# Routed experts: gate and up products from hi and lo parts, and another order of the weight loads

**Profiler page.** One profiled execution on the slowest core, in us unless ns is written; L12 is line 12 of the kernel. 1 busy time (PEld: TensorE's weight loads), 2 busy tenths in 40 slices (PEclk: granted clock), 3 DMA queues, 4 the chain that ended last, 5 costly groups with the idle time before them and its releaser, 6 DMA issues. The chain is left out here.

```text
span 3523.7 us, 35905 instructions
## 1 busy us (share of the span) xinstructions
PE 2638.4 (75%) x10577; PEld 1670.9 (47%) x10577; DVE 2204.6 (63%) x2430; ACT 999.8 (28%) x1600; POOL 1071.8 (30%) x582
## 2 busy tenths in 40 slices
PE   7999366666666666667469779699999769369992
PEld 3444122222222222225345357589889657258881
DVE  5777599999999999996610053467667521211113
ACT  4444222222222222222011021355555221012220
POOL 1112475555555555550210010300000012233334
PEclk9999678888788888788779989799999879679996
DMA  3443755445544456525520145953251431356776
GB/s 137 162 157 126 250 160 150 134 141 190 168 159 146 134 150 188 175 95 179 219 106 24 56 172 203 268 143 71 62 125 51 174 113 46 117 202 240 243 242 230
DMA packets 252369, 537.85 MB, mean 153 GB/s; under 512 B 20564, under 2 KB 83300, under 8 KB 251588
## 3 DMA queue, kind: packets, MB, share of 16 engines
q1 hardware_dynamic: 240084, 494.68, 43.9%
q0 software_dynamic: 12144, 41.43, 3.1%
HBM read 376.46 MB, written 159.57 MB: 152 GB/s over the span
## 5 line engine op out<-in xcount | busy, mean ns | idle before, releaser
L672 PE MATMUL scan_ps_y<-scan_hc,scan_ident 128*128 128x512 f32 x1024 | 666.6, 786 | 397.5 <-DVE scan_hc L635 397.1
L611 DVE TENSOR_TENSOR_SCAN scan_h<-scan_decay,scan_inp 128x1024 f32<-128x1024 f32 x256 | 865.5, 3385 | 36.3 <-POOL scan_inp L596 36.3
L596 POOL TENSOR_TENSOR scan_inp<-scan_du,scan_b_bc 128x1024 f32<-128x1024 f32 x256 | 692.1, 2711 | 546.3 <-DVE scan_h L611 492.4
L672 PEld LDWEIGHTS scan_ps_y<-scan_hc,scan_ident 128*128 128x128 f32 x1024 | 212.8, 228 | 713.8 <-DVE scan_hc L635 543.1
L582 ACT ACTIVATE scan_decay<-scan_delta,scan_a_cur 128x1024 f32<-128x1024 f32 x256 | 293.7, 1148 | 889.2 <-DVE scan_h L611 889.2
L1398 PE MATMUL att_ps_o<-att_pT,att_v 128*128 128x128 f32 x2304 | 304.3, 278 | 0.0
L635 DVE TENSOR_TENSOR scan_hc<-scan_h,scan_ps_c 128x1024 f32<-128x1024 f32 x256 | 303.4, 1190 | 0.0
L1398 PEld LDWEIGHTS att_ps_o<-att_pT,att_v 128*128 128x128 f32 x2304 | 281.9, 194 | 1.3 <-issue 0.6
L1433 ACT ACTIVATE att_p<-att_sm,att_low 128x128 f32<-128x128 f32 (+7 forms) x256 | 198.8, 777 | 183.0 <-DVE att_low L1470 137.2
L1498 DVE COPY att_pT<-att_ps_t 128x512 f32<-128x512 f32 (+3 forms) x256 | 151.3, 591 | 128.0 <-PE att_ps_t L1384 125.4
L1470 DVE CUSTOM_DVE_ANT_0 att_sm<-att_ps_s,att_mask 128x128 f32<-128x128 f32 (+7 forms) x256 | 192.3, 751 | 48.1 <-PE att_ps_s L1371 47.9
(11 more groups left out here) (277 smaller groups left out, 4135.6 us busy)
## 6 DMA issues: line engine op xcount, KB each, us to landing
scan_b_bc<-s_b SPq DMA_DIRECT2D x256, 512.0 KB, 8.9
att_q<-s_q SPq DMA_DIRECT2D x32, 512.0 KB, 13.2
att_kT<-s_k SPq DMA_DIRECT2D x32, 512.0 KB, 14.8
s_xs<-att_zeros POOLq DMA_DIRECT2D x31, 512.0 KB, 12.1
moe_xs<-s_xs SPq DMA_DIRECT2D x31, 512.0 KB, 3.7
moe_wg<-in_wg SPq DMA_DIRECT2D x31, 512.0 KB, 3.9
moe_wu<-in_wu SPq DMA_DIRECT2D x31, 512.0 KB, 4.8
moe_wd<-in_wd SPq DMA_DIRECT2D x31, 512.0 KB, 5.5
```

What stands on the lines that cost most here:

```text
L596: nc.gpsimd.tensor_tensor(inp[:, n % R, :], du[:, b, :], b_bc[:, k, :], ALU.mult).then_inc(inp_ok, 1)
L611: nc.vector.tensor_tensor_scan(h[:, n % NH_, :], decay[:, n % R, :], inp[:, n % R, :], 0.0, ALU.mult, ALU.add).then_inc(scan_ok, 1)
L672: last = nc.tensor.matmul(ps_y[:, b, half * 512:half * 512 + 512], ident[:, :], hc[:, n % R, half * 512:half * 512 + 512], start=(n == 0), ...
```

**Starting point.**

| what | value |
|---|---|
| time, median of 3 (range) | 3526.39 us (3526.03 to 3532.5) |
| the profiled execution: span | 3523.7 us |
| TensorE busy over the span | 2638.4 us (75%) |
| stretch 3200 to 3300 us, all of it routed experts: TensorE busy | 98.64 us of 100 |
| same stretch: VectorE, ScalarE, GpSimd busy | 19.07, 28.40, 32.18 us |
| same stretch: granted TensorE clock, DMA share, rate | 1.00, 0.69, 243 GB/s |

**Computes.**

```python
def _swiglu(x, wg, wu, wd):
    return jax.nn.silu(x @ wg) * (x @ wu) @ wd
...
routed = jnp.zeros_like(x)
for e in range(E):        # E = 16, wg and wu: 512 x 256, wd: 256 x 512
    routed = routed + mask[..., e:e + 1] * _swiglu(x, wg[e], wu[e], wd[e])
```

**Patch.** The raw gate and up weights go into one tile `wgu`, which ScalarE and VectorE split into hi and lo parts; the turned x is written as hi (ScalarE) and lo (VectorE) straight from PSUM. The gate and up products then use `exact_product`, three products for each one before. The raw weights of tile j + 2 are asked for when tile j's are split. The loops leave more tiles at the end unrolled (five in place of one).

```diff
-        wg = s.sb("wg", [P, W, KD, I_E])
-        wu = s.sb("wu", [P, W, KD, I_E])
+        wgu = s.sb("wgu", [P, W, 2, KD, I_E])
+        wgu_hi = s.sb("wgu_hi", [P, W, 2, KD, I_E])
+        wgu_lo = s.sb("wgu_lo", [P, W, 2, KD, I_E])
...
-        xT = s.sb("xT", [P, W, KD, SLOT_TILE])
+        xT_hi = s.sb("xT_hi", [P, W, KD, SLOT_TILE])
+        xT_lo = s.sb("xT_lo", [P, W, KD, SLOT_TILE])
...
 # SyncE
-                s.hold(sp, u_full, Z + j + 1)
-                s.hold(sp, wd_lo_ok, Z + j + 1)
-                load_w(j + W, w)
+            def after_gu_split(j, w):
+                if not fixed(j) or j + W < N_TILES:
+                    s.hold(sp, w_lo_ok, Z + (j + 1) * 2)
+                    load_gu(j + W, w)
...
+            def step(j, w):
+                after_gu_split(j + 2, w)
+                after_turn(j + 2, w)
+                after_d_split(j + 1, 1 - w)
+                store(j, w)
...
 # TensorE
                 pe.wait_ge(t_read, Z + (j + 1) * 2 + 2)
-                pe.wait_ge(w_in[w], Z + (n + 1) * 32)
...
+                    pe.wait_ge(w_lo_ok, Z + j * 2 + g + 1)
                     for m in range(KI):
-                        for k in range(KD):
-                            last = nc.tensor.matmul(ps[:, w, m * SLOT_TILE:(m + 1) * SLOT_TILE], wt[:, w, k, m * P:(m + 1) * P],
-                                                    xT[:, w, k, :], start=(k == 0), stop=(k == KD - 1))
+                        c = slice(m * P, (m + 1) * P)
+                        last = exact_product(nc, ps[:, w, m * SLOT_TILE:(m + 1) * SLOT_TILE],
+                                             [(wgu_hi[:, w, g, k, c], wgu_lo[:, w, g, k, c]) for k in range(KD)], xT)
...
 # ScalarE
+            def split_gu(j, w, n):
+                act.wait_ge(w_in[w], Z + (n + 1) * 32)
+                if not fixed(j) or j >= W:
+                    act.wait_ge(u_full, Z + j - 1)
+                for g in range(2):
+                    nc.scalar.copy(wgu_hi[:, w, g, :, :].bitcast(F32R), wgu[:, w, g, :, :]).then_inc(w_hi_ok, 1)
+
+            def turned(j, w):
...
+                for kk in range(2):
+                    act.wait_ge(t_full, Z + j * 2 + kk + 1)
+                    nc.scalar.copy(xT_hi[:, w, 2 * kk:2 * kk + 2, :].bitcast(F32R), ps_t[:, kk, :, :]).then_inc(t_hi_ok, 1)
...
+            def step(j, w, n, more, more_2):
+                if more:
+                    gate(j + 1, 1 - w)
+                if more_2:
+                    split_gu(j + 2, w, n + 1)
+                    turned(j + 2, w)
+                if more:
+                    split_down(j + 1, 1 - w, n + w)
+                read_out(j, w, n)
...
 # VectorE
+                    nc.vector.tensor_tensor(wgu_lo[:, w, g, :, :].bitcast(F32R), wgu[:, w, g, :, :], wgu_hi[:, w, g, :, :],
+                                            ALU.subtract).then_inc(w_lo_ok, 1)
...
-                    nc.vector.tensor_copy(xT[:, w, 2 * kk:2 * kk + 2, :], ps_t[:, kk, :, :]).then_inc(t_read, 1)
+                    nc.vector.tensor_tensor(xT_lo[:, w, 2 * kk:2 * kk + 2, :].bitcast(F32R), ps_t[:, kk, :, :],
+                                            xT_hi[:, w, 2 * kk:2 * kk + 2, :], ALU.subtract).then_inc(t_read, 1)
...
+                if more_2:
+                    split_gu(j + 2, w)
+                if more:
+                    hidden(j + 1, 1 - w)
                 if more_2:
                     turned(j + 2, w)
```

More of the change, by code:

```diff
@@ L2031, in experts, with fixed @@
         ps_y = s.ps("ps_y", [P, ST, D])
-        consts, ex_in, t_full, t_read, g_full, u_full, silu_ok, h_ok, y_full, y_read = (s.sem(n) for n in (
-            "consts", "ex_in", "t_full", "t_read", "g_full", "u_full", "silu_ok", "h_ok", "y_full", "y_read"))
-        wd_hi_ok, wd_lo_ok, h_hi_ok, h_lo_ok = (s.sem(n) for n in ("wd_hi_ok", "wd_lo_ok", "h_hi_ok", "h_lo_ok"))
+        consts, ex_in, t_full, t_hi_ok, t_read, g_full, u_full, silu_ok, h_ok, y_full, y_read = (s.sem(n) for n in (
+            "consts", "ex_in", "t_full", "t_hi_ok", "t_read", "g_full", "u_full", "silu_ok", "h_ok", "y_full", "y_read"))
+        w_hi_ok, w_lo_ok, wd_hi_ok, wd_lo_ok, h_hi_ok, h_lo_ok = (s.sem(n) for n in (
+            "w_hi_ok", "w_lo_ok", "wd_hi_ok", "wd_lo_ok", "h_hi_ok", "h_lo_ok"))
         w_in, wd_in, x_in, y_out = (s.sems(n, W) for n in ("w_in", "wd_in", "x_in", "y_out"))
         block = s.block()
-        PAIRS = N_TILES // W
+        LOOPS = (N_TILES - 4) // W
+        def fixed(j):
+            return isinstance(j, int)
         @block.sync
@@ L2042, in load_x, with load_gu, load_d, after_turn @@
                 sp.dma_start(xs[:, w, :, :], rows(a["s_xs"], j * SLOT_TILE, SLOT_TILE)).then_inc(x_in[w], 16)
-            def load_w(j, w):
+            def load_gu(j, w):
                 e = sp.value_load(ex[0:1, bass.ds(j, 1)], min_val=0, max_val=E - 1)
-                for dst, name, done in ((wg, "wg", w_in), (wu, "wu", w_in), (wd, "wd", wd_in)):
-                    sp.dma_start(dst[:, w, :, :], a[name][bass.ds(e, 1), :, :].rearrange("e (k p) n -> p (e k) n", p=P)).then_inc(done[w], 16)
+                for g, name in enumerate(("wg", "wu")):
+                    sp.dma_start(wgu[:, w, g, :, :], a[name][bass.ds(e, 1), :, :].rearrange("e (k p) n -> p (e k) n", p=P)).then_inc(w_in[w], 16)
+            def load_d(j, w):
+                e = sp.value_load(ex[0:1, bass.ds(j, 1)], min_val=0, max_val=E - 1)
+                sp.dma_start(wd[:, w, :, :], a["wd"][bass.ds(e, 1), :, :].rearrange("e (k p) n -> p (e k) n", p=P)).then_inc(wd_in[w], 16)
+            def after_turn(j, w):
+                if not fixed(j) or j + W < N_TILES:
+                    s.hold(sp, t_full, Z + (j + 1) * 2)
+                    load_x(j + W, w)
+            def after_gu_split(j, w):
+                if not fixed(j) or j + W < N_TILES:
+                    s.hold(sp, w_lo_ok, Z + (j + 1) * 2)
+                    load_gu(j + W, w)
+            def after_d_split(j, w):
+                if not fixed(j) or j + W < N_TILES:
+                    s.hold(sp, wd_lo_ok, Z + j + 1)
+                    load_d(j + W, w)
             def store(j, w):
@@ L2051, in store @@
                 sp.dma_start(rows(a["s_ys"], j * SLOT_TILE, SLOT_TILE), y[:, w, :, :]).then_inc(y_out[w], 16)
-            def load_after(j, w):
-                s.hold(sp, t_full, Z + (j + 1) * 2)
-                load_x(j + W, w)
-                s.hold(sp, u_full, Z + j + 1)
-                s.hold(sp, wd_lo_ok, Z + j + 1)
-                load_w(j + W, w)
-            sp.dma_start(ident[:, :], a["c_ident"]).then_inc(consts, 16)
-            sp.dma_start(ex[:, :], a["s_expert"]).then_inc(ex_in, 16)
+            def step(j, w):
[3 more added lines that the diff above has]
+                store(j, w)
+            sp.dma_start(ex[:, :], a["s_expert"]).then_inc(ex_in, 16)
+            sp.dma_start(ident[:, :], a["c_ident"]).then_inc(consts, 16)
+            load_x(0, 0)
+            sp.wait_ge(ex_in, Z + 16)
+            load_gu(0, 0)
+            load_x(1, 1)
+            load_gu(1, 1)
             for w in range(W):
-                load_x(w, w)
-            sp.wait_ge(ex_in, Z + 16)
+                load_d(w, w)
             for w in range(W):
-                load_w(w, w)
-            with sp.Fori(0, PAIRS - 1) as i:
+                after_gu_split(w, w)
+                after_turn(w, w)
+            after_d_split(0, 0)
+            with sp.Fori(0, LOOPS) as i:
                 for w in range(W):
[L2071 to L2076, removed]
+                    step(i * W + w, w)
+            for j in range(LOOPS * W, N_TILES):
+                step(j, j % W)
             for w in range(W):
@@ L2092, in turn, with gates_and_ups @@
                     last.then_inc(t_full, 1)
-            def gates_and_ups(j, w, n):
+            def gates_and_ups(j, w):
                 pe.wait_ge(t_read, Z + (j + 1) * 2 + 2)
-                pe.wait_ge(w_in[w], Z + (n + 1) * 32)
                 pe.wait_ge(h_ok, Z + j + 1)
-                for ps, wt, done in ((ps_g, wg, g_full), (ps_u, wu, u_full)):
+                xT = [(xT_hi[:, w, k, :], xT_lo[:, w, k, :]) for k in range(KD)]
+                for g, (ps, done) in enumerate(((ps_g, g_full), (ps_u, u_full))):
+                    pe.wait_ge(w_lo_ok, Z + j * 2 + g + 1)
                     for m in range(KI):
-                        for k in range(KD):
-                            last = nc.tensor.matmul(ps[:, w, m * SLOT_TILE:(m + 1) * SLOT_TILE], wt[:, w, k, m * P:(m + 1) * P],
-                                                    xT[:, w, k, :], start=(k == 0), stop=(k == KD - 1))
+                        c = slice(m * P, (m + 1) * P)
+                        last = exact_product(nc, ps[:, w, m * SLOT_TILE:(m + 1) * SLOT_TILE],
+                                             [(wgu_hi[:, w, g, k, c], wgu_lo[:, w, g, k, c]) for k in range(KD)], xT)
                     last.then_inc(done, 1)
@@ L2119, in step @@
                 if more:
```

(80 more changed lines are left out.)

**Outcome.** The kernel now needs 1.5% less time.

The changed kernel takes 3476.65 us (median of 4 runs, 3474.18 to 3482.32) against 3529.06 us before (4 runs, 3526.03 to 3532.5). The ratio is 0.985, 95% interval 0.9837 to 0.9864: 1.5% faster, 52 us. The profiled execution spans 3473.3 us, against 3523.7.

The account below looks back on a forecast made before the run. The prediction took TensorE to be the limit in the routed-expert stretch. Products saved 38 us, ended transfer waits 4, and the first tile's split cost 4: 38 us less, 3488 us, range 3468 to 3512.

Parts of the forecast that it names:

- cheaper products: Routed experts' gate and up products: 48 at 0.12 us, 5.8 us in place of 7.0, 38 us less over 31 tiles.
- Hidden loads: Gate and up products: weight loads stay hidden, as transposes with a load each follow one another at 0.10 us.
- The rival: Gate and up products: 256 columns cannot hide a 0.19 us load; 2.1 us more a tile, 3591 us; slower 0.08.
- The added work: Splits and copies per tile: ScalarE about 6.8 us of 9.4 in all, VectorE about 4.8, off the path.
- The pauses: Waits for the weight transfer before the gate products: 4.1 us in 28 tiles should go, weights being asked for earlier.
- The start: First tile: it must now be split before its products, costing 3 to 5 us once.
- 38 + 4 - 4: Whole kernel: 38 us from products, 4 from ended transfer waits, less 4 for the first split; 38 us less.

**Why the time fell, and why the prediction held.**

The prediction was 3488 us (3468 to 3512, faster with 0.86). The kernel took 3476.65 us: the side and the range are right, and the gain is 52 us where 38 were forecast. The mechanism forecast, cheaper products on a TensorE that is the limit, is the one that was measured; one of its prices came out by luck, and two gains were sized too small.

**The main cause is the products.** Sixteen plain fp32 products are 32 records at 0.216 us, 6.90 us a tile without a pause; 48 products of hi and lo parts, 256 columns each, start 0.12 us apart, 5.76 us. The prediction took half of the 0.235 us of the 512-column products, 0.12, and 0.12 is what was measured. That is partly luck: the 0.235 is an average with the first product behind the transposes, the others start 0.227 us apart, and half of that is 0.114. A product of half the columns takes a little more than half the time; at 0.114 the 48 would have been forecast at 5.5 us, 0.3 us a tile too low. With plain products put back into the changed kernel, everything else left as it is, the time went from 3476.65 to 3514.70 us and a tile from about 9.35 to 10.51 us; the spans differ by 36.7 us. That leaves 12 of the 52 us for everything else in the change. The Trainium skill, in "FP8 and Floating Point Precision", under TensorE Precision Notes, says that true fp32 takes four passes of the array and names the fourth as lo times lo; the change leaves that one out. The trace agrees in kind: 0.36 us for three products against 0.43 for the two records of a plain one, a bit more than three quarters.

**Hidden loads held.** The rival was that 256 columns are too short to hide a weight load of 0.19 us. The loads overlap one another as well as the products: they too start 0.12 us apart.

**The added work stayed off the path**, as forecast: ScalarE is busy 66% and VectorE 46% of a tile, and from 3150 to 3400 us no product waits for a split. The forecast had the low part of x ready 0.5 us before TensorE needs it; in the tile at 3296 us it is ready at 3298.40, and the next gate product starts at 3298.98. The forecast work, 6.8 and 4.8 us in 9.4, would be 72% and 51%. It came out lower because operations that follow one another overlap: two casts of 1.04 us take 1.99 us together, two subtractions of 1.22 us take 2.36.

**The pauses were undersized: 9.8 us and not 4.1.** The prediction took the 4.1 us that the groups by line name as waiting for the transfer, and read 10.62 us as the distance of all tiles from one pair of them. A matmul's row ends later than the next one could start, so idle time counted from its end is short of the pause, and other parts of it stood as "issue". The distance of the tiles has it whole: 10.86 us on average, 10.54 without a pause. When the kernel before only asked for the gate and up weights earlier, its time fell from 3527.02 to 3519.87 us (0.22%, 0.12 to 0.31) and the tile distance to 10.56 us, 8.6 us less over 29 tiles: the pauses were waits for late requests.

**The end was not in the sum: 7.2 us.** The prediction multiplied one tile by 31 and did not look at the last, where TensorE had nothing left to do while ScalarE copied two outputs, then did the Silu and the hi parts, and GpSimd the lo parts. TensorE waited 5.85 us and then ran the first products of the last tile 0.43 us apart at a granted clock of 0.50. The changed kernel's ScalarE does the Silu first, and the wait is 0.20 us. That it is this order, and not the shorter products, was shown by reordering ScalarE alone in the kernel before: the wait shrank to 0.22 us and the time from 3527.02 to 3512.72 us (0.45%, 0.31 to 0.6), most of the pauses gone with it. From 3150 to 3400 us the requests for weights had waited 23 times for the lo part of the down weights; in the new order they did not once.

**The start was as forecast: 3.3 us.** The prediction set 3 to 5 us for splitting the first tile ahead of its products. From its first transpose to its first gate product TensorE took 9.5 us (3109.35 to 3118.88) where it took 4.7 (3111.49 to 3116.18), and the shorter products of the first two tiles win part of that back. From the first request for x to the first output product the traces have 31.3 us against 28.0.

In the prediction's terms the sum was 38 + 4 - 4 (1.2 us 31 times is 37, so the 38 is a little high by its own working). The traces have 33.9 (29 tiles between the first and the last outputs at 1.17 us, not 31 at 1.2), 9.8, 7.2 and -3.3: 47.6 us. The other 2.8 of the 50.4 us between the two spans lie in stages that the change does not touch. So the gain is larger than forecast because the pauses were taken at less than half and the end at nothing, and no other term made up for that.

**The earlier request is worth far more than the pauses it ended, once products need a split.** With the request moved back to its old place in the changed kernel, it took 3645.57 us (one run): 169 us more, 15.1 us a tile. The split then waits for weights whose request stands behind a store, the store behind ScalarE's output copies, and these behind the split before: a ring of 14.5 us in the turn that was followed.

**What to carry to other kernels.**

Three one-pass products of hi and lo parts beat a plain fp32 product on TensorE, also at 256 columns, where other engines have room for the split: 1.17 us of 10.54 a tile here. Read the pauses of the limiting engine from the distance of equal operations in successive tiles, not from idle columns, and look at the last tile by itself. When an operation on another engine is put ahead of the limiting one, follow its input back to the request and check that no step of that way waits for the operation itself.

**What the runs showed of the hardware.**

- Products of hi and lo parts cost a little more than their columns: 0.120 us for 256 columns, which at 2.4 GHz are 0.107, and 0.227 us for 512, which are 0.213. A record of plain fp32, two of the product's four passes of 256 columns, takes 0.216 us. So each of the new products has about 0.013 us on top, a weight load of its own included, and each plain record 0.002. The Trainium skill, in "TensorE: Matmul & The Clock Gate", under "Wait — 56ns, not 53.3ns?", has back-to-back matmuls start at their columns over 2.4 GHz and about 2.5 ns more. The plain records agree (0.216 us for 512 columns passed); the products of hi and lo parts lie about 0.01 us above it.
- At the end of the kernel before, TensorE was idle for 5.85 us, and the granted clock behind it was 0.50, which is 1.2 GHz: six products took 0.43 us each or more, and the next started 0.23 us apart again. In the changed kernel, where the wait there was 0.20 us, the granted clock stayed at 1.00.
- DMA carried 276 GB/s at a share of 0.78 with TensorE never waiting for it; before, 243 GB/s went with waits. With plain products put back into the changed kernel the rate was 243 GB/s too and no product waited, so the waits before came from late requests, not for want of rate.
